# Placing the context projections of a fused transformer kernel in four self-attention steps instead of eight

**Profiler page.** How to read it: one execution, slowest core, us unless ns; L and a number is a source line. 1 busy time by engine, 2 the same in 40 slices (tenths; PEclk the granted TensorE clock), 3 DMA queues, 4 the chain that set the end, 5 groups by cost and what they waited for, 6 DMA issues and landing times.

```text
span 1116.8 us, 13821 instructions
## 1 busy us (share of the span) xinstructions
PE 932.8 (84%) x5276; PEld 565.6 (51%) x5276; DVE 677.3 (61%) x1204; ACT 453.2 (41%) x622; POOL 380.5 (34%) x268
## 2 busy tenths in 40 slices
PE   3788887775876689999999968768999999998777
PEld 1555554343543445555555567535555545556664
DVE  6666766545564466656756487544666666656763
ACT  2244444333542244454444433314444544543331
POOL 5024121000010046545445533102655445454320
PEclk9789899777987799999999989889999999998899
DMA  5000000100300020000000031000000000000000
GB/s 189 15 19 16 15 13 6 32 1 6 110 0 1 1 67 1 1 1 1 1 1 1 1 111 33 1 0 1 1 1 1 1 1 1 1 1 1 1 1 19
DMA packets 14301, 18.73 MB, mean 17 GB/s; under 512 B 1851, under 2 KB 11164, under 8 KB 14108
## 3 DMA queue, kind: packets, MB, share of 16 engines
q1 hardware_dynamic: 14236, 17.85, 5.3%
HBM read 14.58 MB, written 0.52 MB: 14 GB/s over the span
## 4 chain that ended last, share of the span: by engine, by line
PE 64%; DVE 23%; issue 6%; ACT 5%; POOL 1%; DMA 0%; DVEq 0%; POOLq 0%; ACTq 0%
PE st L979 10%; PE oacc L995 10%; PE work L936 5%; PE work L953 4%; DVE mneg L1597 3%; PE work L943 3%; PE oacc L1016 3%; PE oacc L1223 2%; PE work L1246 2%; PE oacc L1235 2%; PE oacc L1086 2%; DVE mneg L1652 2%; PE work L1256 2%; PE work L1100 2%; DVE peak L1534 1%
## 5 line engine op out<-in xcount | busy, mean ns | idle before, releaser
L1652 DVE TENSOR_REDUCE mneg<-work 128x2 f32<-128x1024 f32 x128 | 155.9, 1222 | 91.4 <-PE work L953 91.1
L1349 ACT ACTIVATE probs<-st 128x1024 f32<-128x1024 f32 x128 | 131.0, 1023 | 101.0 <-PE st L979 101.0
L860 POOL TENSOR_TENSOR psum<-psum,probs 128x1024 f32<-128x1024 f32 x64 | 151.0, 2360 | 54.6 <-ACT probs L1349 50.3
L860 POOL TENSOR_TENSOR psum<-probs 128x1024 f32<-128x1024 f32 x32 | 76.4, 2387 | 204.8 <-ACT probs L1349 204.8
L995 PE MATMUL oacc<-probs,v 128*64 128x512 f32 x512 | 137.4, 615 | 0.0
L871 POOL TENSOR_TENSOR x_res<-x_res,rows 128x512 f32<-128x512 f32 x20 | 25.8, 1289 | 200.6 <-DVE z L1496 200.4
L1648 DVE TENSOR_TENSOR lo<-work,hi 128x1024 fp32r<-128x1024 f32 x32 | 39.2, 1225 | 78.9 <-ACT hi L1404 78.7
L1597 DVE TENSOR_REDUCE mneg<-work 128x8 f32<-128x616 f32 (+4 forms) x57 | 52.4, 931 | 49.2 <-PE work L1159 24.8
L1393 ACT ACTIVATE probs<-work 77x1024 f32<-77x1024 f32 (+3 forms) x50 | 46.6, 937 | 76.3 <-PE work L1195 75.9
L953 PE MATMUL work<-hi 64*128 64x512 f32 x256 | 65.2, 507 | 6.3 <-DVE lo L1648 4.6
L883 POOL TENSOR_TENSOR e<-e,rsum 128x616 f32<-128x616 f32 x32 | 39.0, 1217 | 80.1 <-DVE rsum L1545 80.1
(11 more groups left out here) (222 smaller groups left out, 1936.8 us busy)
## 6 DMA issues: line engine op xcount, KB each, us to landing
kp<-k SPq DMA_DIRECT2D x32, 64.0 KB, 2.0
wa<-wts_in SPq DMA_DIRECT2D x2, 832.0 KB, 6.4
wb<-wts_in SPq DMA_DIRECT2D x1, 1344.0 KB, 11.6
rows<-rows_in SPq DMA_DIRECT2D x1, 896.0 KB, 6.6
w_l3m<-wts_in SPq DMA_DIRECT2D x1, 768.0 KB, 4.5
w_l2m<-wts_in SPq DMA_DIRECT2D x1, 768.0 KB, 4.3
ks<-k SPq DMA_DIRECT2D x32, 19.5 KB, 1.8
x_res<-x_in SPq DMA_DIRECT2D x2, 256.0 KB, 4.1
```

The costliest lines, as they stand in the source:

```text
L860: pool.tensor_tensor(total, one, probs2[:, u], ALU.add).then_inc(pair_added, 1)
L1349: act.activation(probs2[:, u], st[:, :, :], ACT.Exp, scale=HB ** -0.5).then_inc(st2_taken, 1)
L1652: dve.tensor_reduce(mneg[:, u, 0:HB + 1:HB], w[:, :, :], AX.X, ALU.max, negate=True).then_inc(work_free[it.slot], 1)
```

**Timings so far.**

- time, median of 3 runs: 1118.7 us (1118.63 to 1120.77)
- the profiled execution: time, span: 1118.63 us, 1116.8 us
- TensorE (PE) busy: 932.8 us, 84%
- VectorE (DVE) busy: 677.3 us, 61%
- ScalarE (ACT) busy: 453.2 us, 41%
- GpSimd (POOL) busy: 380.5 us, 34%
- mean granted TensorE clock: 0.928
- chain that ended last, by engine: PE 64%, DVE 23%, issue 6%, ACT 5%

**Task.**

```python
def _attention(xq, xkv, wq, wk, wv, wo, bo):
    q = (xq @ wq).reshape(B, S, N_HEADS, D_HEAD)
    k = (xkv @ wk).reshape(B, T, N_HEADS, D_HEAD)
    v = (xkv @ wv).reshape(B, T, N_HEADS, D_HEAD)
    attn = jnp.einsum('bihd,bjhd->bhij', q, k) * D_HEAD ** (-0.5)
    attn = jax.nn.softmax(attn, axis=-1)
    return jnp.einsum('bhij,bjhd->bihd', attn, v).reshape(B, S, D_ATTN) @ wo + bo
h = _layernorm(x, ln1_g, ln1_b)
x = _attention(h, h, sa_wq, sa_wk, sa_wv, sa_wo, sa_bo) + x         # self-attention
h = _layernorm(x, ln2_g, ln2_b)
x = _attention(h, cond_emb, ca_wq, ca_wk, ca_wv, ca_wo, ca_bo) + x  # cross-attention
h = _layernorm(x, ln3_g, ln3_b)
a, gate = jnp.split(h @ ff_w1 + ff_b1, 2, axis=-1)
x = a * jax.nn.gelu(gate, approximate=False) @ ff_w2 + ff_b2 + x
```

**Patch.** The jobs KV and G of the 8 head pairs stood one pair to a step, KV in gap0 and G in gap2 of steps 6 to 13. Now they stand two pairs to a step in steps 10 to 13: KV of the first in gap0, G of the first and KV of the second in gap1, G of the second in gap2. What stood beside them in step 9 (XA, adding the first sample's attention output to x, and LS, the statistics of its layer norm) stays in step 9 and its gaps, and LR stays at the start of step 10. Both blocks, L2 and L3, use the list.

```diff
@@ -364,11 +364,12 @@
                 beside = {"start": [("LR", layer, 1, 1)], "gap2": [("LZ", layer, 1, 1)]}
             if s == 3:
                 beside = {"gap2": [("LNT", layer, 1, 1)]}
-            if 6 <= s < 6 + PAIRS:
-                beside = {"gap0": [("KV", layer, s - 6)], "gap2": [("G", layer, s - 6)]}
             if s == PAIRS + 1:
-                beside["gap0"].insert(0, ("XA", layer, 0))
-                beside["gap2"].append(("LS", layer, 2, 0))
+                beside = {"gap0": [("XA", layer, 0)], "gap2": [("LS", layer, 2, 0)]}
+            if 10 <= s < 14:
+                p = 2 * s - 20
+                beside = {"gap0": [("KV", layer, p)], "gap1": [("G", layer, p), ("KV", layer, p + 1)],
+                          "gap2": [("G", layer, p + 1)]}
             if s == PAIRS + 2:
                 beside["start"] = [("LR", layer, 2, 0)]
             if s == 14:
```

**After the run.** Change in run time: +0.56%.

| | before | changed |
|---|---|---|
| time, median | 1119.05 us | 1125.12 us |
| ratio to the kernel before | | 1.0056, interval 1.004 to 1.0073 |
| profiled execution: time, span | 1118.63 us, 1116.8 us | 1126.92 us, 1125.1 us |
| PE, DVE, ACT, POOL busy | 932.8, 677.3, 453.2, 380.5 us | 936.4, 676.9, 453.7, 380.6 us |
| granted TensorE clock | 0.928 | 0.924 |

The kernel became 0.56% slower (6.1 us). The profiled spans differ by 8.3 us, of which 2.3 us lie ahead of the first step that the change touches. That 2.3 us says nothing of the change: over the seven profiles of this study step 6 of L2, with the same work ahead of it in all of them, began between 481.56 and 487.62 us.

The account below looks back on a forecast made before the run. TensorE was taken as the limit in the changed steps. Per layer, +2.4 us for doubled steps and +0.8 us for step 9 gave +6.3 us over both layers: 1125.0 us, range 1121.4 to 1128.2.

Parts of the forecast that it names:

- The main cause: Gap1 of doubled steps: KV waits for VectorE's maximum (until 488.11), so the scores start at 489.0 to 489.2 instead of 486.67.
- The second pair of a step: Steps 10 to 13: it costs 2.3 to 2.5 us, some 0.6 over the 1.80 saved; +2.4 us a layer.
- A premise that did not hold: Steps 6 to 13: no work is taken away, so if the pairs only moved, the time would stay.
- Step 9: Layer-norm statistics on VectorE delay QK's accumulator: 1 us estimated without KV and G, 0.25 us before; +0.8 us a layer.
- The sum for the steps: Steps 6 to 13 go from 130.15 us to about 133.3 us in both layers, +6.3 us.
- the clock as full: The granted clock is full in steps without context work and in steps with one KV and one G.
- The strongest objection: TensorE makes up the wait later in the step: doubled steps under 17.8 us each, kernel at about 1117.5 us.

**Why the forecast time was close, and which terms were off.**

**The main cause, as forecast.** The kernel became 0.56% slower (1125.12 instead of 1119.05 us) in the main because TensorE, in each step that now carries two pairs, waits for VectorE ahead of the second KV. TensorE takes its work in list order, and M, G and the second KV stand one after the other on two alternating accumulators. So this KV needs the accumulator of M, which VectorE frees only when its maximum of 1.23 us is done. TensorE stands idle for 1.06 us ahead of the second KV, and the scores behind it wait too. A doubled step takes 18.45 us; a step without context work takes 14.33 us and one with a single pair 16.14 us. With only the second KV moved behind the next block of scores, and the order on the accumulators kept, the idle time was gone, the doubled step took 17.32 us, and the kernel ended at 1116.39 us, 0.3% faster than the kernel before (ratio 0.997, 0.9956 to 0.9983) where the changed one is 0.56% slower. With G and KV behind each other in one gap and a single pair to a step, the 1.06 us of idle time was there without doubling, and the kernel took 1131.06 us (ratio 1.0092).

**The second pair of a step.** The prediction read 2.3 to 2.5 us for it: KV cannot start before the maximum ends. Measured: 18.45 - 16.14 = 2.31 us, so the step was right. Against the 1.80 us that the pair saves elsewhere it is 0.51 us a step (0.6 was forecast).

**A premise that did not hold.** The prediction held that the time would stay if the pairs only moved, so that the wait alone made the loss. With the second KV behind the scores, where the pairs are doubled and the wait is gone, steps 6 to 13 took 127.91 us instead of 130.15 us. The gain comes with the place of G, not with two pairs in a step. Where G stands right behind M, it does not wait for ScalarE's copy of V: a step with a single pair in the order M, G, KV took 16.65 us, 1.06 us of it the wait for the maximum, which leaves 15.59 us against the 16.14 us of the old order. So the 0.51 us is the difference of a wait of 1.06 us and a gain of 0.55 us. The prediction's 2.3 to 2.5 us held both parts, as it read them from the start of the next scores, but did not tell them apart.

**Step 9, mis-sized.** The statistics of the layer norm run on VectorE ahead of the reciprocal that frees the accumulator for QK. The prediction took 1 us over a light step, and 0.8 us a block as net loss. The mechanism is in the trace of the changed kernel (L1480 writes the statistics, L1526 is the reciprocal, L937 a matmul of QK):

```profile
536.88 0.38 DVE L1480 BATCH_NORM_AGGREGATE mv<-stats 128x2 f32<-128x6 f32 x4
537.29 0.26 DVE L1526 RECIPROCAL rden<-work 128x16 f32<-128x16 f32 x1
...
537.60 1.98 PE L937 MATMUL work<-hT,wa 128*128 128x512 f32 x4 [0.46 <-DVE rden L1526]
```

but TensorE idles for 0.46 us there, and the step takes 15.02 us, 0.69 us over a light step. It was 0.25 us over its neighbours before, so the net loss is 0.4 us.

**The sum for the steps, mis-sized.** Per block, against the kernel before: steps 6 to 8 save 3 x 1.80 = 5.4 us, step 9 saves 16.39 - 15.02 = 1.4 us, step 10 loses 19.05 - 16.94 = 2.1 us, steps 11 to 13 lose 3 x 2.3 = 6.9 us. That is 2.3 us where 3.2 us were forecast, 4.5 us for both blocks instead of 6.3 us. With the new placement in one block alone, the steps of that block took 132.4 us and those of the other 130.2 us.

**A term the prediction did not have.** It took the clock as full in these steps, and in steps 6 to 13 it was. But in step 14 of block L3 of the profiled execution TensorE ran for about 3.4 us at half its clock, and the step took 19.16 us instead of 17.57 us, 1.6 us more. The windows below are of 1 us each, in the profile of the changed kernel: TensorE is idle until 1003.1, waiting for the maximum, and then:

```profile
1002.00:1003.00 1.00, 0.00 (x0) 0.00 (x0) 1.00 (x1) 0.00 (x0) 1.00 (x1) 1.00 0.00 0
1003.00:1004.00 1.00, 0.88 (x6) 0.61 (x8) 0.38 (x2) 0.22 (x1) 1.00 (x2) 0.96 0.00 0
1004.00:1005.00 1.00, 1.00 (x4) 0.00 (x0) 0.97 (x2) 0.37 (x1) 0.83 (x1) 0.50 0.00 0
...
1006.00:1007.00 1.00, 1.00 (x8) 0.64 (x4) 0.14 (x1) 0.00 (x0) 0.00 (x0) 0.50 0.00 0
1007.00:1008.00 1.00, 1.00 (x9) 0.61 (x6) 0.00 (x0) 0.50 (x1) 0.00 (x0) 0.84 0.00 0
```

The granted clock is 0.50, that is 1.2 GHz, from 1004 to past 1007, and 2.4 GHz before and after. The Trainium skill, "TensorE: Matmul & The Clock Gate", section "What's actually happening", names these same two rates; the rows agree. Its section "A second HAM failure mode: psum-queue depth-cycling" tells of a kernel that cycles through PSUM banks, in which TensorE idles briefly between groups of matmuls often enough that its clock goes back and forth between the two levels. The runs bear this out only in part. Ahead of the fall stands one wait, of 1.66 us, and a wait of 1.64 to 1.66 us stands at this place in step 14 of both blocks in all seven profiles, 14 times; the clock fell behind three of them. All three are in block L3 with the new placement in it (steps of 19.16, 19.17 and 19.04 us against 17.57 to 17.62 us elsewhere).

That does not make the placement the cause. Those three steps also began at nearly the same time in the execution, 988.5 to 989.3 us, and step 14 of L3 in the four other profiles began at 982.5 to 984.8 us or at 996.3 us. So the spell may hang on when the wait falls, which the change moves, but which the stretch ahead of step 6 moves by up to 6 us from profile to profile as well. No run here holds the one fixed and changes the other, and the cause of the spell stays open.

**How the total came out.** The steps give 4.5 us, three quarters of the measured 6.1 us. The spell would give the other 1.6 us, if the executions without a profile have it too, and no run shows that. The totals cannot decide it: the interval of the ratio (1.004 to 1.0073) is 4.5 to 8.2 us, the changed kernel timed a second time was 4.7 us behind (ratio 1.0042), and the new placement in one block alone cost 3.6 us in L3 and 1.5 us in L2 (ratios 1.0032 and 1.0013). The forecast of 6.3 us was too high by 1.8 us in the steps and had nothing outside them. That it came within 0.2 us of the measured difference is in part luck.

**The strongest objection fell, but a part of it was true.** It said that TensorE would make up for the wait later in the step, as G's wait for ScalarE's copy of V shrinks, and that a doubled step would then stay under 17.8 us. The step took 18.45 us. In the kernel before each G waited 0.35 us for that copy, 16 times; in the changed one the first G of a doubled step has no such wait, and only the second still has it, 8 times:

```profile
590.75 0.50 PE L1035 MATMUL work<-kT,wb 64*128 64x156 f32 x3 [0.34 <-ACT v L1408]
```

Two pairs had 0.70 us of TensorE idle before and have 1.06 + 0.34 = 1.40 us in a doubled step: the wait that the first G no longer has gives back 0.35 of the 1.06 us. TensorE's busy time for two pairs fell by another 0.19 us (17.05 us in the doubled step against 14.34 + 2 x 1.45 us), which leaves the 0.51 us.

**What to carry to other kernels.**

Where jobs take two accumulators in turn, count two places back from a job that you move: what it waits for is the read-out of that job, and everything behind it on TensorE waits as well. A job on a third accumulator put between them hid the wait here: 2.99 us for two pairs in a step instead of 4.12 us, with the same work. And compare step by step at the same clock, since a total that agrees can hide a mis-sized term, and a small net loss can be the difference of a gain and a larger wait.

**What was not expected of the hardware.**

TensorE went to half clock in step 14 of block L3, behind a single wait of 1.66 us in a stretch at full clock, and the step took 19.16 us at a granted clock of 0.91 where the kernel before, with the same matmuls and the same wait, took 17.57 us at 1.00. The spell came at the same step in a second profile of the changed kernel (19.17 us) and with the new placement in block L3 alone (19.04 us), and was absent with it in block L2 alone (17.62 us). Whether it hangs on the placement or on the time at which the wait falls is open.
